# A four-stage graph kernel: 272 of the 784 scatters of its edge sort moved between the gathers of the first two stages

## The chip, the cores and the metric

The kernel runs on one core of a Trainium2 chip. The metric is the device time in microseconds. The kernel before was run three times: median 4982.26 us, from 4979.53 to 4984.9.

## The reference

There are 100,000 nodes with 64 features and 50,000 edges (source, destination, type, weight). Four graph layers follow one another, each with a residual:

```python
h = relu(layernorm(x)); x = x + sage2(h, src, dst)            # two SAGE layers
h = relu(layernorm(x)); x = x + segment_sum(h[dst], src)      # summed over the other end
h = relu(layernorm(x)); x = x + rgcn(h, src, dst, edge_type)  # 8 relations and a self loop
h = relu(layernorm(x)); x = x + segment_sum(h[src] * edge_weight, dst)
```

A SAGE layer is `h @ W_self + (segment_sum(h[src], dst) / degree) @ W_neigh + b`. The second layer sums by source, the other ones by destination. So the edges are needed in two orders: sorted by destination (table 0) and sorted by source (table 1).

## The kernel before

The kernel runs in blocks, each closed by a barrier of all engines: `load_weights`, `place_edges`, and then `phase` five times, as A, B, C, D and E.

`place_edges` sorts the edges. The 50,000 edges stand as 128 partitions x T = 392 columns. For each of the two orders (a = 0, 1) VectorE and TensorE count, column by column, at which place each edge belongs (`heat`, `rank`, `climb`). After each group of G = 8 columns (NG = 49 groups) VectorE writes the row numbers of both orders with one instruction (L399) and raises `rowed`. GpSimd waits for it and sends, for each column and each order, one indirect DMA (L150): it writes 128 rows, one from each partition, from `load[a]` to their places in the table `placed_dst` or `placed_src` in HBM. A row of table 0 has 5 words of 4 bytes, one of table 1 has 3. Beside it the same stage computes the layer norm and the first matrix products of all nodes. After the 49 groups VectorE works out which slot of the main loop handles which block of nodes (`slots`, up to L475). When all 784 scatters have landed, SyncE loads both tables back to `edges[0]` and `edges[1]` (L135), and the block ends.

`phase` is a main loop over slots; a slot is three chunks of 128 sorted edges that go to one block of 512 nodes. GpSimd gathers the feature rows of all T columns of edges (L675), one indirect DMA a column of 128 edges, in 49 groups of 8:

```python
for g in range(NG):
    for c in range(g * G, g * G + G):
        nc.gpsimd.indirect_dma_start(out=far[:, c, 0:D], ...).then_inc(gathered[g % U], 16)
    if g > 0:
        pool.wait_ge(gathered[(g - 1) % U], ((g - 1) // U + 1) * 16 * G)
        pool.sem_inc(landed, 1)
```

`far` holds all columns, so no gather waits for a buffer. The VectorE loop (`steps`) handles U = 4 slots a round. Its spread (L858) of the first slot of round r waits until `landed` is at least r + 2. The signal after the last group (`FREED`) frees all later rounds. In each slot VectorE also builds the placing matrix (L849), adds the sum of TensorE (L918) and, in A and B, averages and adds the node's own part (L935, L943), and in B the residual (L954). SyncE fetches the blocks of nodes (L657), ScalarE stores the results. A and B read `edges[0]`; C is the only one that reads `edges[1]`, and D and E read `edges[0]` again.

Of the kernel before, what the change touches and what calls it, by code (L numbers as in the profile page):

```python
# [11 lines left out]
G = 8  # L12
# [11 lines left out]
PC = 16  # L24
NP = NB * BLK // (128 * PC)
FREED = 1024
FAR = 1.0e6
EPS = 1e-5
ROUND = float(3 << 22)
fp32, i32, bf16 = mybir.dt.float32, mybir.dt.int32, mybir.dt.bfloat16  # L30
ALU, ACT, AX = mybir.AluOpType, mybir.ActivationFunctionType, mybir.AxisListType
assert NP == NG and NB * BLK % (128 * PC) == 0 and 128 * T >= E and SMAX + LEAD + U <= SROOM <= 128 * J and NBP <= 256


def tensors(nc, ctx):
# [28 lines left out]
def place_edges(nc, io, keepers):  # L64

    with ExitStack() as ctx:
# [11 lines left out]
        typ, wgt = sb("typ", [128, T], i32), sb("wgt", [128, T])  # L78
        tmp_i = sb("tmp_i", [128, 4, T], i32)
        blk = [sb(f"blk{a}", [128, T]) for a in range(2)]  # L80
        load = [sb(f"load{a}", [128, T, PW[a]]) for a in range(2)]
        lo, hi = sb("lo", [128, 2, T], bf16), sb("hi", [128, 2, T], bf16)
        lo_hot, hi_hot = [sb(f"lo_hot{a}", [128, T, LO], bf16) for a in range(2)], [sb(f"hi_hot{a}", [128, T, HI], bf16) for a in range(2)]
        cnt, cum, start = (sb(n, [LO, 2, HI]) for n in ("cnt", "cum", "start"))
# [3 lines left out]
        junk = [sb(f"junk{a}", [128, NBP]) for a in range(2)]  # L88
        pos = sb("pos", [128, 2, T])
        pos_i, low_i, high_i = (sb(n, [128, 2, G], i32) for n in ("pos_i", "low_i", "high_i"))  # L90
        row = sb("row", [128, 2, T], i32)
        s_i, e_i, first_i = (sb(n, [128, NB + 1], i32) for n in ("s_i", "e_i", "first_i"))
        first, nwin, stretched, nslot, shifted, floor_, slot0, slot1 = (
            sb(n, [128, NB]) for n in ("first", "nwin", "stretched", "nslot", "shifted", "floor", "slot0", "slot1"))
# [26 lines left out]
        @block.sync  # L121
        def _(sp):
            for raw_t, name in zip((*raw, typ, wgt), ("dst", "src", "etype", "ew")):
                sp.dma_start(raw_t[:, :], io[name].rearrange("(p t) -> p t", t=T)).then_inc(loaded, 16)

            def load_x(b):
                until(sp, centred, b)
                sp.dma_start(x0[:, :, :].rearrange("p c d -> p (c d)"), x_v[bass.ds(b, 1), :, :].rearrange("b p w -> (b p) w")).then_inc(x_in, 16)

            load_x(0)  # L130
            with sp.Fori(1, NP) as b:
                load_x(b)
            sp.wait_ge(scattered, 1)
            for a in range(2):
                sp.dma_start(edges[a][:, 0:T, :].rearrange("p t w -> p (t w)"),  # L135
                             io["tab"][a].rearrange("(p t) w -> p (t w)", t=T)).then_inc(edges_in, 16)
            sp.wait_ge(edges_in, 32)

        @block.gpsimd
        def _(pool):  # L140
            nc.gpsimd.iota(iota_i[:, :], pattern=[[1, NBP]], base=0, channel_multiplier=0).then_inc(iota_made, 1)
            nc.gpsimd.iota(pidx_i[:, :], pattern=[[128, J]], base=0, channel_multiplier=1).then_inc(iota_made, 1)
            for g in range(NG):
                pool.wait_ge(rowed, g + 1)
                if g >= 4:
                    pool.wait_ge(sent[g % 4], (g // 4) * 16 * 2 * G)
                for c in range(G):
                    t = g * G + c
                    for a in range(2):
                        nc.gpsimd.indirect_dma_start(  # L150
                            out=io["tab"][a], out_offset=bass.IndirectOffsetOnAxis(ap=row[:, a, t:t + 1], axis=0),
                            in_=load[a][:, t, :], in_offset=None).then_inc(sent[g % 4], 16)
            for k in range(4):
                pool.wait_ge(sent[k], ((NG - 1 - k) // 4 + 1) * 16 * 2 * G)
            pool.sem_inc(scattered, 1)

        @block.tensor
# [125 lines left out]
        def _(dve):  # L283
# [96 lines left out]
            def ranks(g, final=False):  # L380
                for c in range(G):
                    t = g * G + c
                    for a in range(2):
                        rank(a, c, t)
                        if not (final and c > 0):
                            heat(a, (c - 1) % G, t + G - 1)
                    if c in norm_at:
                        norm_at[c](g)

                for a in range(2):  # L390
                    dve.wait_ge(ranked[a], g * G + G)
                    dve.sem_inc(row_steps, 1)
                now = pos[:, :, bass.ds(g * G, G)]
                v.tensor_copy(pos_i[:, :, :], now).then_inc(row_steps, 1)
                dve.wait_ge(row_steps, g * 5 + 3)
                v.tensor_scalar(low_i[:, :, :], pos_i[:, :, :], 127, None, ALU.bitwise_and).then_inc(row_steps, 1)
                v.tensor_scalar(high_i[:, :, :], pos_i[:, :, :], 7, None, ALU.logical_shift_right).then_inc(row_steps, 1)
                dve.wait_ge(row_steps, g * 5 + 5)
                v.scalar_tensor_tensor(out=row[:, :, bass.ds(g * G, G)], in0=low_i[:, :, :], scalar=float(T), in1=high_i[:, :, :],  # L399
                                       op0=ALU.mult, op1=ALU.add).then_inc(rowed, 1)  # L400

            def slots(a):

# [86 lines left out]
def phase(nc, io, keepers, tag, a, rows_of, h_of, x_of, weights, bias, x_to, h_to,  # L490
          degrees=False, weighted=False, relational=False, sage=False, norm=True, edge_norm=False, chained=False):

    with ExitStack() as ctx:
# [62 lines left out]
        turn_made, turn_out = S("turn_made"), S("turn_out")  # L556
        taken, primed = sem(q("slot_taken")), sem(q("primed"))
        gathered, landed = S("gathered"), sem(q("landed"))
        if edge_norm:
            edge_total, edge_centred, edge_squared, edge_varied, edge_rooted, edge_inverse, edge_scaled = (  # L560
                sem(q(n)) for n in ("edge_total", "edge_centred", "edge_squared", "edge_varied", "edge_rooted", "edge_inverse", "edge_scaled"))
# [66 lines left out]
        def store(eng):  # L628

            def stage(n, u, r):  # L630
                b = eng.value_load(ids[0:1, 1, bass.ds(n, 1)], min_val=0, max_val=NB + U - 1)  # L631
                until(eng, added[u] if chained else mixed[u], r + 1)
                if bias:
                    for k in range(2):
                        eng.dma_start(view(io[h_to[k]])[bass.ds(b, 1), :, :].rearrange("b p w -> (b p) w"), made[:, u, k, :]).then_inc(stored[u], 16)
                for t, src in () if bias else ((x_to, xn), (None if norm else h_to, hn)):
                    if t is not None:
                        eng.dma_start(view(io[t])[bass.ds(b, 1), :, :].rearrange("b p w -> (b p) w"), src[:, u, :]).then_inc(stored[u], 16)
            return stage
# [11 lines left out]
        @block.sync  # L651
        def _(sp):
            def fetch_block(t, dst, arrived, used, first_only=False):
                def stage(n, u, r):
                    b = sp.value_load(ids[0:1, 3 if first_only else 0, bass.ds(n, 1)], min_val=0, max_val=NB + U)
                    until(sp, used[u], r)
                    sp.dma_start(dst[:, u, :], view(io[t])[bass.ds(b, 1), :, :].rearrange("b p w -> (b p) w")).then_inc(arrived[u], 16)  # L657
                return stage

            own_ahead, x_ahead = lead if relational else 5, 8 if chained else norm_lead + 3  # L660
            steps(sp, [*([(fetch_block(h_of, hb, own_in, turn_out if relational else whole, relational), own_ahead)] if own else []),
                       *([(fetch_block(x_of, xb, x_in, summed if chained else mixed, chained), x_ahead)] if x_of else []),
                       *([(store(sp), 0)] if relational else [])])
            if relational:
                land(sp, stored, n_out, 0)
            if own:
                land(sp, own_in, 1, own_ahead)
            if x_of:
                land(sp, x_in, 1, x_ahead)

        @block.gpsimd
        def _(pool):
            for g in range(NG):
                for c in range(g * G, g * G + G):
                    nc.gpsimd.indirect_dma_start(  # L675
                        out=far[:, c, 0:D], out_offset=None, in_=io[rows_of][0:NB * BLK, :],
                        in_offset=bass.IndirectOffsetOnAxis(ap=edges[:, c, 0:1].bitcast(i32), axis=0)).then_inc(gathered[g % U], 16)
                if g > 0:
                    pool.wait_ge(gathered[(g - 1) % U], ((g - 1) // U + 1) * 16 * G)
                    pool.sem_inc(landed, 1)  # L680
            pool.wait_ge(gathered[(NG - 1) % U], ((NG - 1) // U + 1) * 16 * G)
            pool.sem_inc(landed, FREED)

# [420 lines left out]
def build(nc, io):  # L1104
    with ExitStack() as ctx:
        def sb(name, shape, dt=fp32):
            return ctx.enter_context(nc.sbuf_tensor(name, shape, dt))

        for name in ("Y0", "S0", "Y1", "S1", "X1", "X2", "H4", "X3"):
# [5 lines left out]
            "base": [sb(f"base{a}", [128, SROOM]) for a in range(2)],  # L1115
            "ids": [sb(f"ids{a}", [1, 4, SROOM], i32) for a in range(2)],
            "iters": [sb(f"iters{a}", [128, 1], i32) for a in range(2)],
            "edges": [sb(f"edges{a}", [128, NCH, PW[a]]) for a in range(2)],
            "sage0": sb("w_sage0", [128, 2, 2, D]), "sage1": sb("w_sage1", [128, 2, 2, D]), "own": sb("w_own", [128, 2, 2 * D]),
            "w_rel": sb("w_rel", [128, REL // 2, D]), "ones3": sb("ones3", [3, 128], bf16),  # L1120
# [45 lines left out]
```

## Time and profile before

| | |
|---|---|
| median of three runs | 4982.26 us |
| profiled execution | 4981.34 us |
| its span | 4979.4 us |
| place stage (with the weights) | 0 to 1137 us |
| stage A | 1137 to 1934 us |
| stage B | 1935 to 2652 us |
| stages C, D, E | 2654 to 4979 us |

The profile is of one execution. An engine is said to be busy while it runs an instruction; for GpSimd and an indirect DMA this is the time in which the DMA is issued, not that in which its data moves. The stage borders are read from the timeline, at the first operation of a stage.

### The profile page before, as it was taken

The numbers are of one execution on the slowest core, as the hardware profiler recorded it, in microseconds if no ns is written. First come the engines' busy times: TensorE is split into PE (matmuls) and PEld (weight loads), VectorE is DVE, ScalarE is ACT, GpSimd is POOL, SyncE is SP. The second block draws the span as 40 slices with busy tenths as digits, with TensorE's granted clock in tenths as the row PEclk, the third lists the DMA queues.
The fourth block names the chain that finished last, engine by engine and source line by source line (L and its number), as shares of the span: only waits on it lengthen the run. The fifth ranks groups of instructions, "written<-read, shape, count | busy, mean of one in ns | idle before, by whom it ended". The sixth has DMA issues, their size and how long they took to land. (4 is left out here: it accounts for less than half of the span.)

```text
span 4979.4 us, 97838 instructions
## 1 busy us (share of the span) xinstructions
PE 3453.4 (69%) x16161; PEld 2468.7 (50%) x16161; DVE 3885.6 (78%) x9615; ACT 1457.2 (29%) x3623; POOL 3016.6 (61%) x2754
## 2 busy tenths in 40 slices
PE   4888888605888886555553666565799999556667
PEld 3444444303555554333332444444688888445455
DVE  6888888715777776888886888888688888567777
ACT  1222222101222221000002555555233333155555
POOL 2777777777777403888855777500777730077771
PEclk9777777658999998899997888989899999889999
DMA  1222222103444433555543444433344443334443
GB/s 40 91 89 90 90 91 90 65 2 100 132 131 131 120 108 97 140 141 141 140 133 85 125 125 127 118 101 108 88 127 128 128 115 103 98 91 117 114 116 105
DMA packets 536134, 533.24 MB, mean 107 GB/s; under 512 B 107762, under 2 KB 485618, under 8 KB 536052
## 3 DMA queue, kind: packets, MB, share of 16 engines
q1 hardware_dynamic: 255284, 252.16, 16.5%
q10 hardware_dynamic: 192960, 214.26, 12.4%
q0 software_dynamic: 87808, 66.01, 8.0%
q14 instruction: 64, 0.52, 0.0%
q8 instruction: 18, 0.29, 0.0%
HBM read 288.61 MB, written 243.43 MB: 107 GB/s over the span
## 5 line engine op out<-in xcount | busy, mean ns | idle before, releaser
L675 POOL DMA_INDIRECT far<-Y,edges x784 | 941.5, 1201 | 498.0 <-POOLq L47 259.7
L675 POOL DMA_INDIRECT far<-X,edges x784 | 844.0, 1076 | 622.7 <-POOLq L47 384.3
L675 POOL DMA_INDIRECT far<-H,edges x392 | 429.5, 1096 | 416.0 <-POOLq L47 296.8
L701 PE MATMUL B_ps_sum<-B_spread,B_place 128*128 128x256 f32 x1278 | 359.8, 422 | 360.7 <-DVE B_place L849 224.5
L150 POOL DMA_INDIRECT placed_dst<-load,row x392 | 399.9, 1020 | 189.6 <-issue 119.2
L701 PE MATMUL A_ps_sum<-A_spread,A_place 128*128 128x260 f32 x1278 | 333.3, 397 | 243.0 <-DVE A_spread L858 139.4
L701 PEld LDWEIGHTS B_ps_sum<-B_spread,B_place 128*128 128x128 f32 x1278 | 243.8, 205 | 476.7 <-DVE B_place L849 300.1
L150 POOL DMA_INDIRECT placed_src<-load,row x392 | 400.1, 1021 | 119.6 <-issue 119.6
L349 DVE SCALAR_TENSOR_TENSOR junk<-iota,blk,acc 128x208 f32<-128x208 f32 x784 | 332.4, 425 | 156.6 <-PE acc L211 134.2
L699 PE MATMUL C_ps_sum<-C_xb,ident 128*128 128x256 f32 x418 | 169.1, 492 | 342.0 <-DVE C_spread L858 227.9
L701 PEld LDWEIGHTS A_ps_sum<-A_spread,A_place 128*128 128x128 f32 x1278 | 226.9, 191 | 313.4 <-issue 231.8
L701 PE MATMUL C_ps_sum<-C_spread,C_place 128*128 128x256 f32 x1254 | 369.6, 440 | 0.0
L701 PE MATMUL E_ps_sum<-E_spread,E_place 128*128 128x256 f32 x1278 | 313.6, 382 | 0.0
L701 PE MATMUL D_ps_sum<-D_spread,D_place 128*128 128x256 f32 x1278 | 313.5, 382 | 0.0
L701 PEld LDWEIGHTS C_ps_sum<-C_spread,C_place 128*128 128x128 f32 x1254 | 285.8, 228 | 54.0
L191 PE MATMUL rows<-w_sage,turned 128*128 128x256 f32 x784 | 302.1, 522 | 0.0
L699 PE MATMUL E_ps_sum<-E_xb,ident 128*128 128x256 f32 x426 | 146.4, 425 | 222.3 <-DVE E_spread L858 125.6
L209 PE MATMUL acc<-block_hot,not_before 128*128 128x208 bf16 x782 | 230.3, 310 | 94.3 <-DVE junk L349 85.6
L811 ACT ACTIVATE A_made<-A_ps_mix 128x512 f32<-128x512 f32 x209 | 124.8, 597 | 579.4 <-PE A_ps_mix L723 579.4
L699 PEld LDWEIGHTS C_ps_sum<-C_xb,ident 128*128 128x128 f32 x418 | 79.4, 226 | 416.9 <-issue 411.9
L701 PEld LDWEIGHTS E_ps_sum<-E_spread,E_place 128*128 128x128 f32 x1278 | 245.0, 192 | 34.0
L759 ACT ACTIVATE E_apart<-iota,E_rel 128x128 f32<-128x128 f32 x645 | 211.8, 391 | 140.3 <-issue 74.9
(250 smaller groups left out, 8228.6 us busy)
## 6 DMA issues: line engine op xcount, KB each, us to landing
D_hb<-H SPq DMA_DIRECT2D x216, 128.0 KB
E_xb<-X SPq DMA_DIRECT2D x216, 128.0 KB
A_hb<-S SPq DMA_DIRECT2D x213, 128.0 KB
B_hb<-S SPq DMA_DIRECT2D x213, 128.0 KB
D_xb<-X SPq DMA_DIRECT2D x213, 128.0 KB
B_xb<-in_x SPq DMA_DIRECT2D x212, 128.0 KB
C_xb<-X SPq DMA_DIRECT2D x212, 128.0 KB
Y<-A_made ACTq DMA_DIRECT2D x208, 128.0 KB
```

What stands on the lines that cost most here:

```text
L150: nc.gpsimd.indirect_dma_start(out=io["tab"][a], out_offset=bass.IndirectOffsetOnAxis(ap=row[:, a, t:t + 1], axis=0), in_=load[a][:, t, :] ...
L191: mm = nc.tensor.matmul(out[:, k * 256:(k + 1) * 256], turned0[:, 2 * q + k, :], keepers["sage0"][:, :, :, :].rearrange("p c s d -> p (c s ...
L209: nc.tensor.matmul(acc[a][:, 0:NBP], not_before[:, :], hot[a][:, (c - 1) % G, :], start=False, stop=True, skip_group_check=True)
L349: v.scalar_tensor_tensor(out=junk[a][:, :], in0=iota[:, :], scalar=blk[a][:, bass.ds(t, 1)], in1=acc[a][:, 0:NBP], op0=ALU.is_equal, op1=A ...
L675: nc.gpsimd.indirect_dma_start(out=far[:, c, 0:D], out_offset=None, in_=io[rows_of][0:NB * BLK, :], in_offset=bass.IndirectOffsetOnAxis(ap ...
L699: nc.tensor.matmul(p[:, 0:W], ident[:, :], xb[:, u, :], start=True, stop=False)
L701: mm = nc.tensor.matmul(p[:, 0:sums], place[:, u % held, k, :], spread[:, u % 2, k, :, :].rearrange("p c d -> p (c d)"), start=(k == 0 and ...
L759: d = nc.scalar.activation(apart[:, u % 2, k, :], iota[:, 0:128], ACT.Abs, bias=rel[:, u, k:k + 1])
L811: nc.scalar.activation(made[:, u, :, :].rearrange("p s (c d) -> p c s d", d=D), ps_mix[u % 2][:, :].rearrange("p (c s d) -> p c s d", s=2, ...
```

## The change

All 392 scatters of table 0 stay in the place stage, and so do 120 of the 392 of table 1 (`EARLY`: two or three with each group). The other 272 are sent by GpSimd in A and B, 136 in each, two or three behind each group of gathers (`LATE`). For that the row numbers of table 1 are kept in a buffer of their own (`src_row`) past the place stage, and the rows to be scattered stand in `edges[1]` itself. So each group has two instructions for the row numbers instead of one. The place stage now loads table 0 alone. Table 1 is loaded by SyncE at the end of B, behind its last block fetch and a wait for B's scatters. Ahead of its last signal GpSimd waits for all scatters of the stage.

```diff
+EARLY = [g * 120 // NG for g in range(NG + 1)]
+LATE = {"A": [EARLY[NG] + g * 136 // NG for g in range(NG + 1)], "B": [EARLY[NG] + 136 + g * 136 // NG for g in range(NG + 1)]}
...
-        load = [sb(f"load{a}", [128, T, PW[a]]) for a in range(2)]
+        load, row = [sb("load0", [128, T, PW[0]]), keepers["edges"][1][:, 0:T, :]], [sb("row0", [128, T], i32), keepers["src_row"]]
...
             sp.wait_ge(scattered, 1)
-            for a in range(2):
-                sp.dma_start(edges[a][:, 0:T, :].rearrange("p t w -> p (t w)"),
-                             io["tab"][a].rearrange("(p t) w -> p (t w)", t=T)).then_inc(edges_in, 16)
-            sp.wait_ge(edges_in, 32)
+            sp.dma_start(edges[0][:, 0:T, :].rearrange("p t w -> p (t w)"), io["tab"][0].rearrange("(p t) w -> p (t w)", t=T)).then_inc(edges_in, 16)
+            sp.wait_ge(edges_in, 16)
...
+            in_flight = [0] * 4
             for g in range(NG):
                 pool.wait_ge(rowed, g + 1)
                 if g >= 4:
-                    pool.wait_ge(sent[g % 4], (g // 4) * 16 * 2 * G)
-                for c in range(G):
-                    t = g * G + c
-                    for a in range(2):
+                    pool.wait_ge(sent[g % 4], in_flight[g % 4])
+                for a, columns in ((0, range(g * G, g * G + G)), (1, range(EARLY[g], EARLY[g + 1]))):
+                    for t in columns:
                         nc.gpsimd.indirect_dma_start(
-                            out=io["tab"][a], out_offset=bass.IndirectOffsetOnAxis(ap=row[:, a, t:t + 1], axis=0),
+                            out=io["tab"][a], out_offset=bass.IndirectOffsetOnAxis(ap=row[a][:, t:t + 1], axis=0),
                             in_=load[a][:, t, :], in_offset=None).then_inc(sent[g % 4], 16)
+                in_flight[g % 4] += 16 * (G + EARLY[g + 1] - EARLY[g])
...
-                v.scalar_tensor_tensor(out=row[:, :, bass.ds(g * G, G)], in0=low_i[:, :, :], scalar=float(T), in1=high_i[:, :, :],
-                                       op0=ALU.mult, op1=ALU.add).then_inc(rowed, 1)
+                for a in range(2):
+                    made = v.scalar_tensor_tensor(out=row[a][:, bass.ds(g * G, G)], in0=low_i[:, a, :], scalar=float(T), in1=high_i[:, a, :],
+                                                  op0=ALU.mult, op1=ALU.add)
+                made.then_inc(rowed, 1)
...
+            if tag == "B":
+                for k in range(U):
+                    sp.wait_ge(scattered[k], 16 * sum(LATE[tag][g + 1] - LATE[tag][g] for g in range(k, NG, U)))
+                sp.dma_start(keepers["edges"][1][:, 0:T, :].rearrange("p t w -> p (t w)"), io["tab"][1].rearrange("(p t) w -> p (t w)", t=T)).then_inc(edges_in, 16)
+                sp.wait_ge(edges_in, 16)
...
                 if g > 0:
                     pool.wait_ge(gathered[(g - 1) % U], ((g - 1) // U + 1) * 16 * G)
                     pool.sem_inc(landed, 1)
+                if tag in LATE:
+                    until(pool, scattered[g % U], 16 * sum(LATE[tag][b + 1] - LATE[tag][b] for b in range(g % U, g, U)))
+                    for t in range(LATE[tag][g], LATE[tag][g + 1]):
+                        nc.gpsimd.indirect_dma_start(
+                            out=io["tab"][1], out_offset=bass.IndirectOffsetOnAxis(ap=keepers["src_row"][:, t:t + 1], axis=0),
+                            in_=keepers["edges"][1][:, t, :], in_offset=None).then_inc(scattered[g % U], 16)
+            if tag in LATE:
+                for k in range(U):
+                    pool.wait_ge(scattered[k], 16 * sum(LATE[tag][g + 1] - LATE[tag][g] for g in range(k, NG, U)))
             pool.wait_ge(gathered[(NG - 1) % U], ((NG - 1) // U + 1) * 16 * G)
             pool.sem_inc(landed, FREED)
```

## Rows read from the trace of the kernel before

**Rows 1.** The page: span, busy time, share and instructions of engines.

```profile
span 4979.4 us, 97838 instructions
...
PE 3453.4 (69%) x16161; PEld 2468.7 (50%) x16161; DVE 3885.6 (78%) x9615; ACT 1457.2 (29%) x3623; POOL 3016.6 (61%) x2754
```

**Rows 2.** Windows: length, busy time of each engine, TensorE clock, DMA share, GB/s.

```profile
1030.00:1125.00 95.00, 0.00 (x0) 0.00 (x0) 0.00 (x0) 0.00 (x0) 71.93 (x76) 0.50 0.03 2
1165.00:1680.00 515.00, 444.67 (x1833) 297.25 (x1831) 402.22 (x990) 121.74 (x280) 402.85 (x369) 1.00 0.46 130
1965.00:2560.00 595.00, 308.43 (x1095) 208.64 (x1095) 524.34 (x1092) 0.00 (x0) 484.08 (x365) 0.94 0.52 140
```

**Rows 3.** Groups, GpSimd: scatters in 100 to 940, then in 1024 to 1128.

```profile
L150 POOL DMA_INDIRECT placed_dst<-load,row x315 | 324.8, 1031 | 96.1 <-issue 96.1
...
L150 POOL DMA_INDIRECT placed_dst<-load,row x41 | 39.2, 957 | 12.5 <-issue 12.5
```

**Rows 4.** Timeline (start, length, instruction, idle before): VectorE's groups, the stage's end.

```profile
89.28 0.17 DVE L399 SCALAR_TENSOR_TENSOR row<-low_i,high_i 128x16 int32<-128x16 int32 x1
...
941.68 0.17 DVE L399 SCALAR_TENSOR_TENSOR row<-low_i,high_i 128x16 int32<-128x16 int32 x1
941.78 0.40 DVE L404 CAST s_i<-srow 128x197 int32<-128x197 f32 x1
...
1023.27 0.70 DVE L475 COPY base<-rows 128x544 f32<-128x544 f32 x1
...
1127.63 0.96 POOL L150 DMA_INDIRECT placed_src<-load,row  x1 [0.30 <-issue]
1129.82 0.34 SPq L135 DMA_DIRECT2D edges<-placed_dst  x1
...
1137.15 0.22 DVE L999 MEMSET far<- 128x195 f32 x1 [113.17 <-PEq L47]
```

**Rows 5.** Stage A: gathers of 1160 to 1685 as a group, first and last spread.

```profile
L675 POOL DMA_INDIRECT far<-Y,edges x375 | 410.9, 1096 | 114.3 <-issue 109.1 <-DMA far<-Y,edges 5.2
...
1160.28 0.97 DVE L858 TENSOR_TENSOR A_spread<-far,A_hot 128x780 f32 x1 [17.77 <-POOLq L680]
...
1929.50 0.96 DVE L858 TENSOR_TENSOR A_spread<-far,A_hot 128x780 f32 x1
```

**Rows 6.** Stage B: gathers of 1960 to 2560 as a group; single gathers and spreads.

```profile
L675 POOL DMA_INDIRECT far<-Y,edges x369 | 488.6, 1324 | 112.4 <-issue 99.0 <-DMA far<-Y,edges 13.4
...
1955.58 0.94 POOL L675 DMA_INDIRECT far<-Y,edges  x1 [0.30 <-issue]
...
1958.35 0.96 DVE L858 TENSOR_TENSOR B_spread<-far,B_hot 128x768 f32 x1 [19.30 <-POOLq L680]
...
2566.94 1.09 POOL L675 DMA_INDIRECT far<-Y,edges  x1 [0.30 <-issue]
...
2571.60 0.96 DVE L858 TENSOR_TENSOR B_spread<-far,B_hot 128x768 f32 x1
...
2650.07 0.95 DVE L858 TENSOR_TENSOR B_spread<-far,B_hot 128x768 f32 x1
```

**Rows 7.** Timeline of one slot of B: GpSimd, then VectorE.

```profile
2303.30 1.58 POOL L675 DMA_INDIRECT far<-Y,edges  x1 [0.30 <-issue]
2305.19 1.09 POOL L675 DMA_INDIRECT far<-Y,edges  x1 [0.30 <-issue]
...
2304.65 0.47 DVE L918 SCALAR_TENSOR_TENSOR B_agg<-B_agg,keep,B_ps_sum 128x256 f32<-128x256 f32 x1
```

**Rows 8.** The end of B and the start of C; table 1's load, us to landing.

```profile
2649.66 0.33 SPq L657 DMA_DIRECT2D B_xb<-in_x  x1
...
2654.19 0.27 DVE L1006 MEMSET C_agg<- 128x256 f32 x1 [2.50 <-PEq L47]
...
edges<-placed_src SPq DMA_DIRECT2D x1, 588.0 KB, 5.7
```

More of the change, by code:

```diff
@@ L31 @@
 ALU, ACT, AX = mybir.AluOpType, mybir.ActivationFunctionType, mybir.AxisListType
-assert NP == NG and NB * BLK % (128 * PC) == 0 and 128 * T >= E and SMAX + LEAD + U <= SROOM <= 128 * J and NBP <= 256
+assert LATE["B"][NG] == T and NP == NG and NB * BLK % (128 * PC) == 0 and 128 * T >= E and SMAX + LEAD + U <= SROOM <= 128 * J and NBP <= 256
 def tensors(nc, ctx):
@@ L90, in place_edges @@
         pos_i, low_i, high_i = (sb(n, [128, 2, G], i32) for n in ("pos_i", "low_i", "high_i"))
-        row = sb("row", [128, 2, T], i32)
         s_i, e_i, first_i = (sb(n, [128, NB + 1], i32) for n in ("s_i", "e_i", "first_i"))
@@ L145, in _ @@
                 if g >= 4:
-                    pool.wait_ge(sent[g % 4], (g // 4) * 16 * 2 * G)
-                for c in range(G):
-                    t = g * G + c
-                    for a in range(2):
+                    pool.wait_ge(sent[g % 4], in_flight[g % 4])
+                for a, columns in ((0, range(g * G, g * G + G)), (1, range(EARLY[g], EARLY[g + 1]))):
+                    for t in columns:
                         nc.gpsimd.indirect_dma_start(
-                            out=io["tab"][a], out_offset=bass.IndirectOffsetOnAxis(ap=row[:, a, t:t + 1], axis=0),
+                            out=io["tab"][a], out_offset=bass.IndirectOffsetOnAxis(ap=row[a][:, t:t + 1], axis=0),
                             in_=load[a][:, t, :], in_offset=None).then_inc(sent[g % 4], 16)
+                in_flight[g % 4] += 16 * (G + EARLY[g + 1] - EARLY[g])
             for k in range(4):
-                pool.wait_ge(sent[k], ((NG - 1 - k) // 4 + 1) * 16 * 2 * G)
+                pool.wait_ge(sent[k], in_flight[k])
             pool.sem_inc(scattered, 1)
@@ L558, in phase @@
         gathered, landed = S("gathered"), sem(q("landed"))
+        scattered, edges_in = S("scattered"), sem(q("edges_in"))
         if edge_norm:
@@ L1117, in build @@
             "iters": [sb(f"iters{a}", [128, 1], i32) for a in range(2)],
+            "src_row": sb("src_row", [128, T], i32),
             "edges": [sb(f"edges{a}", [128, NCH, PW[a]]) for a in range(2)],
```

## The prediction, made before the changed kernel was run

> **What bounds the kernel now.** I read the page's engine lines first, then the windows stage by stage, then the timeline at the stage borders, because no engine is the bound of the whole: VectorE is busy 78% and GpSimd 61% [rows 1], and which of them sets the end changes from stage to stage.
>
> *Place stage.* VectorE makes row numbers in 49 groups, from 89.28 to 941.68 us, so 852.4 / 48 = 17.76 us a group. It ends its last operation at 1023.27 + 0.70 = 1023.97 us. GpSimd sends 16 scatters a group, each 1.34 us from start to start ((324.8 + 96.1) / 315), which is 21.4 us, more than VectorE's 17.76. So GpSimd falls behind and sends its last scatter at 1127.63 us; VectorE has then waited 113.2 us [rows 3, 4]. In that stretch TensorE and VectorE do nothing [rows 2]. GpSimd bounds this stage.
>
> *Stage A.* VectorE starts its first spread at 1160.28 and the 213th and last at 1929.50: 769.2 / 212 = 3.63 us a slot, 14.51 us a round of four slots. GpSimd sends a gather every (410.9 + 114.3) / 375 = 1.40 us [rows 5], 11.2 us for the eight of a group. One round needs one group, so GpSimd has 3.3 us to spare in each. TensorE is busy 445 of 515 us at its full clock [rows 2] and follows close behind VectorE.
>
> *Stage B.* 691.7 / 212 = 3.26 us a slot, 13.05 us a round. A gather now takes (488.6 + 112.4) / 369 = 1.63 us, 13.03 us a group. GpSimd has nothing to spare: its last gather ends at 2568.03 and the round that needs it (r = 47, slot 188) starts at 2571.60 [rows 6]. Taking the 1.8 us that the sixteenth gather (end 1956.52) needs before the first spread at 1958.35, the cover is 1.8 us.
>
> Why the gathers slow down is seen inside one slot of B: a gather started at 2303.30 runs 1.58 us and ends just after VectorE's operation on PSUM starts at 2304.65; the next takes 1.09 [rows 7]. Without VectorE at work a gather takes 0.94 + 0.30 = 1.25 us [rows 6]. So two fit into a slot of VectorE, and no third.
>
> **The change part by part.**
>
> *Place, fewer scatters.* A group has 8 + 120/49 = 10.45 scatters, at 1.34 us 14.0 us, below VectorE's 17.76. GpSimd keeps up, sends the last 11 after 941.68, at 1.26 us each [rows 3] until about 956, and table 0 is back some 7 us later, 60 us ahead of VectorE's end. VectorE's end at 1023.97 becomes the bound. The one row operation of a group becomes two; the next instruction starts 0.10 us after it [rows 4], so 49 x 0.10 = 4.9 us; bounds 0 (hidden in its waits for TensorE) and 49 x 0.17 = 8.3. The hand-over to the next stage I take as the 2.5 us that VectorE waited between B and C [rows 8]. A then starts at 1023.97 + 4.9 + 2.5 = 1031.4 instead of 1137.15: -105.8 us. Bounds: -112 (no row cost, hand-over 1.3) and -100.
>
> *Stage A.* 136 scatters are added, 136/49 = 2.776 a group, 10.776 issues instead of 8. Their price in A is not shown. It lies between 1.25 us, a gather with VectorE quiet (a scatter there takes 1.26), and 1.40, a gather beside A's VectorE. While VectorE runs a round of 14.51 us, 14.51 / 1.40 = 10.36 issues fit; the remaining 0.41 are sent while VectorE waits, thus at 1.25: 0.52 us a round. From round 0 to round 47 that is 47 x 0.52 = 24.4 us. Two scatters precede the sixteenth gather: 2.5 us at the start. The signal for round 47 comes after the last three scatters: 3.8 us. What follows round 47 (25 slots) is as before. Sum +30.7 us. Bounds: +6 (only the two ends) and 47 x (10.776 x 1.40 - 14.51) + 6.3 = +34; beyond that up to +45 where both ends are slower.
>
> *Stage B.* The same 136 scatters, but here eight issues already fill VectorE's round. All 2.776 come on top. While GpSimd sends them, VectorE has used up its rows and waits for the next group to land, so they cost what an issue costs beside a quiet VectorE, 1.25: the round grows from 13.05 to 16.52 us. 47 x 3.47 = 163.1; with 2.5 at the start and 3.8 at round 47, +169.4. Bounds: from above every issue at 1.63, a round of 17.55 us: 47 x 4.50 + 6.3 = +218. From below every issue at 1.25, a round of 13.47: 47 x 0.42 + 6.3 = +26. The low end has the trace against it, since with VectorE at work no third issue fits into a slot, so I take the middle value, nearest to the upper part.
>
> *What is queued behind.* The new waits on GpSimd are for scatters sent four groups ago and cost nothing: gathers with the same kind of wait show the plain 0.30 us between them. The wait for all scatters stands ahead of the last signal and is in the 3.8 us.
>
> *The table at the end of B.* SyncE's last block fetch is issued at 2649.66, near the end of B, so the load that now follows it is not covered. It lands 5.7 us after its issue [rows 8]: 2650.0 + 5.7 + 1.3 for the hand-over is 2657.0, against C's start at 2654.19 before: +2.8 us. Bounds 0 and 6. C, D and E keep their work.
>
> Sum: -105.8 + 30.7 + 169.4 + 2.8 = +97 us. The profiled execution took 4981.3 us (span 4979.4), 1 us under the median of 4982.3. Forecast 4981.3 + 97 = 5078 us. The same work takes longer because it is moved from 113 us in which only GpSimd worked, to a stage in which GpSimd has 1.8 us of cover.
>
> **The rivals.**
>
> 1. *The scatters fit between the gathers of B* (the other sign). If the slow 1.63 us is only GpSimd being paced by VectorE, more issues could be packed in at 1.25: B +26, A +6, place -112, in all 4981 - 77 = 4904 us. It wins from the point where B grows by less than 105.8 - 30.7 - 2.8 = 72 us, so (72 - 6.3) / 47 = 1.4 us a round, 14.45 us for 10.776 issues or 1.34 us each. For it: the match of 13.03 with 13.05 us. Against: right behind a 1.58 us gather the next starts 0.3 us later and still needs 1.09 [rows 7]; there is no free gap in the trace of B. Chance 6%.
> 2. *The scatters pay the contended price*, A +34, B +218: 4981 + 149 = 5130 us. For it: VectorE does not wait the whole time in which scatters are sent. Chance 10%.
> 3. *The small writes hold up the gathers behind them in the same DMA queue.* A scatter is written about 1.2 us after its issue ends (1128.59, next load issued 1129.82) [rows 4]; if each group of gathers in A and B landed that much later, 94 x 1.2 = 113 us more, 5191 us. Against: 76 scatters in 95 us load the DMA engines by 0.03, so 0.03 x 16 x 95 / 76 = 0.6 us of engine time each, and B's load is 0.52 [rows 2]. Chance 4%. The Trainium skill (DMA: Bandwidth & Descriptors, Specifications) states that below 512 B a transfer becomes a read-modify-write; by that rule this rival is the likelier one, while the 0.03 here speaks against its weight.
> 4. *The scatters slow VectorE.* If each of the 136 of A held VectorE for its 0.96 us, A would grow by another 131 us: 5209. Against: VectorE's slot in B is 3.26 us beside gathers (613.3 / 188) and 3.27 after them (78.5 / 24) [rows 6]. Chance 2%. The Trainium skill (SBUF — State Buffer, Who interferes with whom) states that whichever of the two starts first keeps the shared port pair for the whole instruction and the other blocks; the trace bears out only one direction of it, GpSimd waiting.
> 5. *Place gives back less than it should*, because VectorE's end part after 941.68 gets slower with another neighbour on the machine, or table 0 comes late: half of the gain, 5078 + 50 = 5128. Chance 4%.
>
> **How the numbers follow.** The forecast has 72%, the rivals 6, 10, 4, 2 and 4, and 2% are left for what I do not see. A measurement of this kernel tells about 0.2% (10 us) from no change. Faster by more: rival 1, 6%. Within: 2%, a mix of rival 1 and the forecast. Slower by more: 92%. The range from 5035 to 5135 us reaches over rivals 2 and 5 and down to a round of 15.6 us in B.
>
> **What would show it.** Place: the first gather of A near 1032 us, VectorE and not GpSimd last. A: first to last spread some 25 us longer than 769, with short waits of VectorE for GpSimd's signal. B: 691.7 grows to about 855, VectorE waits about 3.5 us once a round for the signal, the round is 16.5 us. Gathers per us of B rise a little while VectorE waits. C starts some 3 us after what B's last operation would give. I am wrong if rounds of B stay under 14.5 us, or if VectorE's own operations in A are longer.

## The result, and the profile after

The changed kernel took 5061.84 us (median of four runs, 5057.71 to 5078.26), the kernel before 4983.58 us (median of four, 4979.53 to 4985.42). The ratio is 1.0164, interval 1.0144 to 1.0184: slower by 78 us. The profiled execution of the changed kernel took 5063.26 us with a span of 5061.4, which is 82.0 us longer than the span before; the stages below are cut from these two spans.

| us | place | A | B | C, D, E | span |
|---|---|---|---|---|---|
| before | 1137.8 | 797.7 | 719.2 | 2324.8 | 4979.4 |
| after | 1034.6 | 833.4 | 865.2 | 2328.2 | 5061.4 |
| change | -103.2 | +35.7 | +146.0 | +3.4 | +82.0 |
| forecast | -105.8 | +30.7 | +172.2 | 0 | +97 |

In this table a stage goes from its first gather to the first gather of the next one, so the table's load at the end of B belongs to B.

The page, with the engines as in [rows 1] and the two groups of scatters and the spread of B (busy us, mean ns, idle before them):

```profile
span 5061.4 us, 97940 instructions
...
PE 3571.0 (71%) x16161; PEld 2540.2 (50%) x16161; DVE 3898.7 (77%) x9664; ACT 1457.7 (29%) x3623; POOL 3005.6 (59%) x2754
...
L149 POOL DMA_INDIRECT placed_dst<-load,row x392 | 408.8, 1043 | 385.2 <-DVE src_row L400 280.7
L692 POOL DMA_INDIRECT placed_src<-edges,src_row x272 | 283.3, 1042 | 82.9 <-issue 70.1
L875 DVE TENSOR_TENSOR B_spread<-far,B_hot 128x768 f32 x213 | 202.8, 952 | 157.1 <-POOLq L688 150.7
```

VectorE is busy 13 us more than before and GpSimd 11 us less; TensorE's 118 us more are the same 16161 matmuls at a lower clock. None of this is 82 us of work on the path. What grew is idle time, and the last row names it: 150.7 us ahead of B's spreads, ended by GpSimd's signal. In the place stage GpSimd now waits for VectorE (280.7 us).

The end of the place stage, to be held against [rows 4]:

```profile
950.87 0.17 DVE L400 SCALAR_TENSOR_TENSOR row<-low_i,high_i 128x8 int32<-128x8 int32 x1
950.95 0.16 DVE L400 SCALAR_TENSOR_TENSOR src_row<-low_i,high_i 128x8 int32<-128x8 int32 x1
...
964.59 0.96 POOL L149 DMA_INDIRECT placed_src<-edges,src_row  x1 [0.30 <-issue]
967.73 0.34 SPq L135 DMA_DIRECT2D edges<-placed_dst  x1
...
1032.22 0.70 DVE L477 COPY base<-rows 128x544 f32<-128x544 f32 x1
1034.00 0.22 DVE L1016 MEMSET far<- 128x195 f32 x1 [1.08 <-PEq L49]
1034.63 1.27 POOL L683 DMA_INDIRECT far<-Y,edges  x1 [69.08 <-POOLq L49]
```

VectorE's wait of 113.17 us at the border has become 1.08 us, and GpSimd waits 69 us there instead.

Stage A (1060 to 1770) and stage B (1900 to 2640) as groups on GpSimd, beside [rows 5, 6]:

```profile
L683 POOL DMA_INDIRECT far<-Y,edges x376 | 419.5, 1116 | 114.8 <-issue 114.8
L692 POOL DMA_INDIRECT placed_src<-edges,src_row x130 | 137.1, 1054 | 39.6 <-issue 32.9 <-DMA far<-Y,edges 6.7
...
L683 POOL DMA_INDIRECT far<-Y,edges x373 | 455.9, 1222 | 113.8 <-issue 113.5 <-DMA placed_src<-edges,src_row 0.3
L692 POOL DMA_INDIRECT placed_src<-edges,src_row x128 | 132.1, 1032 | 39.0 <-issue 34.1 <-DMA far<-Y,edges 4.9
```

A gather of B now takes (455.9 + 113.8) / 373 = 1.53 us from start to start, where it took 1.63. A scatter takes (132.1 + 39.0) / 128 = 1.34. In A all issues together have 711.0 us for 506, or 1.405 each.

VectorE's waits for GpSimd's signals (us in total, times, longest), L688 for a group and L699 for the last of the stage:

```profile
DVE B_spread L875 <- POOLq L688: 150.7, 47, 22.1
...
DVE A_spread L875 <- POOLq L688: 49.9, 26, 20.5
DVE B_spread L875 <- POOLq L699: 6.4, 1, 6.4
...
DVE A_spread L875 <- POOLq L699: 4.3, 1, 4.3
```

The spreads at the ends of the stages and at round 47:

```profile
1059.87 0.97 DVE L875 TENSOR_TENSOR A_spread<-far,A_hot 128x780 f32 x1 [20.51 <-POOLq L688]
1775.84 0.97 DVE L875 TENSOR_TENSOR A_spread<-far,A_hot 128x780 f32 x1 [4.33 <-POOLq L699]
1861.96 0.97 DVE L875 TENSOR_TENSOR A_spread<-far,A_hot 128x780 f32 x1
1893.68 0.96 DVE L875 TENSOR_TENSOR B_spread<-far,B_hot 128x768 f32 x1 [22.10 <-POOLq L688]
2646.13 0.96 DVE L875 TENSOR_TENSOR B_spread<-far,B_hot 128x768 f32 x1 [6.38 <-POOLq L699]
2724.68 0.95 DVE L875 TENSOR_TENSOR B_spread<-far,B_hot 128x768 f32 x1
```

After the first spread VectorE waits in every round of B, (150.7 - 22.1) / 46 = 2.80 us, and in 25 rounds of A, 29.4 us in all (0.6 a round). Round 47 waits longer, as its signal comes after the last scatters. Without this excess, B has (2646.13 - (6.38 - 2.80) - 1893.68) / 47 = 15.93 us a round, and A (1775.84 - (4.33 - 0.6) - 1059.87) / 47 = 15.15.

One round of B, GpSimd and then VectorE, where [rows 7] showed one slot:

```profile
2306.51 0.98 POOL L692 DMA_INDIRECT placed_src<-edges,src_row  x1 [0.30 <-issue]
2307.79 1.12 POOL L692 DMA_INDIRECT placed_src<-edges,src_row  x1 [0.30 <-issue]
2309.21 1.11 POOL L683 DMA_INDIRECT far<-Y,edges  x1 [0.30 <-issue]
2310.62 1.54 POOL L683 DMA_INDIRECT far<-Y,edges  x1 [0.30 <-issue]
...
2320.40 0.94 POOL L683 DMA_INDIRECT far<-Y,edges  x1 [0.30 <-issue]
2321.65 1.00 POOL L692 DMA_INDIRECT placed_src<-edges,src_row  x1 [0.30 <-issue]
...
2307.11 0.96 DVE L875 TENSOR_TENSOR B_spread<-far,B_hot 128x768 f32 x1 [2.01 <-POOLq L688]
...
2323.20 0.96 DVE L875 TENSOR_TENSOR B_spread<-far,B_hot 128x768 f32 x1 [2.90 <-POOLq L688]
```

While VectorE works through its four slots, gathers take 1.1 and 1.5 us by turns, as before. VectorE then stops for 2.9 us, and the gather sent in that gap (2320.40) takes 0.94. So the wait shortens a gather too, where the forecast of B had left all eight at 1.63. The signal comes no later than before: 1.86 us lie between the end of this gather (2321.34) and VectorE's next spread, and 1.83 us lay between the sixteenth gather and the first spread [rows 6].

The window 1900 to 2640 of B (length, busy time of PE, weight load, DVE, ACT and POOL, TensorE's granted clock, DMA share, GB/s), which answers to the third row of [rows 2]:

```profile
1900.00:2640.00 740.00, 407.09 (x1117) 269.24 (x1116) 539.07 (x1113) 0.00 (x0) 587.25 (x501) 0.78 0.42 115
```

The end of B, beside [rows 8]:

```profile
2724.96 0.34 SPq L670 DMA_DIRECT2D edges<-placed_src  x1
2732.76 0.27 DVE L1023 MEMSET C_agg<- 128x256 f32 x1 [6.46 <-PEq L49]
```

### The profile page after: what moved, and what is told of

Read it like the earlier page. It is cut to its first block and busy times, and to the rows that moved or that the text cites. A ratio compares the mean times of both kernels' runs of the same rounds, so it can differ in the third digit from the quotient of the medians.

```text
span 5061.4 us, 97940 instructions
## 1 busy us (share of the span) xinstructions
PE 3571.0 (71%) x16161; PEld 2540.2 (50%) x16161; DVE 3898.7 (77%) x9664; ACT 1457.7 (29%) x3623; POOL 3005.6 (59%) x2754
## 5 line engine op out<-in xcount | busy, mean ns | idle before, releaser
L683 POOL DMA_INDIRECT far<-X,edges x784 | 856.6, 1093 | 627.0 <-POOLq L49 388.6
L683 POOL DMA_INDIRECT far<-Y,edges x784 | 911.3, 1162 | 401.6 <-issue 238.4
L718 PE MATMUL B_ps_sum<-B_spread,B_place 128*128 128x256 f32 x1278 | 454.8, 508 | 407.8 <-issue 239.6
L149 POOL DMA_INDIRECT placed_dst<-load,row x392 | 408.8, 1043 | 385.2 <-DVE src_row L400 280.7
L718 PEld LDWEIGHTS B_ps_sum<-B_spread,B_place 128*128 128x128 f32 x1278 | 301.9, 253 | 560.7 <-issue 342.9
L692 POOL DMA_INDIRECT placed_src<-edges,src_row x272 | 283.3, 1042 | 82.9 <-issue 70.1
L875 DVE TENSOR_TENSOR B_spread<-far,B_hot 128x768 f32 x213 | 202.8, 952 | 157.1 <-POOLq L688 150.7
L811 ACT ACTIVATE C_edge_sq<-far 128x512 f32 (+1 forms) x49 | 30.1, 614 | 884.4 <-DVE far L886 884.4
```

The costliest lines, as they stand in the source:

```text
L149: nc.gpsimd.indirect_dma_start(out=io["tab"][a], out_offset=bass.IndirectOffsetOnAxis(ap=row[a][:, t:t + 1], axis=0), in_=load[a][:, t, :] ...
L683: nc.gpsimd.indirect_dma_start(out=far[:, c, 0:D], out_offset=None, in_=io[rows_of][0:NB * BLK, :], in_offset=bass.IndirectOffsetOnAxis(ap ...
L692: nc.gpsimd.indirect_dma_start(out=io["tab"][1], out_offset=bass.IndirectOffsetOnAxis(ap=keepers["src_row"][:, t:t + 1], axis=0), in_=keep ...
L718: mm = nc.tensor.matmul(p[:, 0:sums], place[:, u % held, k, :], spread[:, u % 2, k, :, :].rearrange("p c d -> p (c d)"), start=(k == 0 and ...
L811: nc.scalar.activation(edge_sq[:, :, :], far[:, bass.ds(g * G, G), 0:D], ACT.Square).then_inc(edge_squared, 1)
L875: v.tensor_tensor(spread[:, u % 2, :, :, :], rows, picks, ALU.mult).then_inc(spread_made[u], 1)
```

## The experiments

The first four keep the changed kernel and only deal out table 1's 392 scatters differently between place, A and B. Where a stage has none, its waits for them are left out. Changed, in all four (E, NA and NB stand for the numbers):

```diff
-EARLY = [g * 120 // NG for g in range(NG + 1)]
-LATE = {"A": [EARLY[NG] + g * 136 // NG ...], "B": [EARLY[NG] + 136 + g * 136 // NG ...]}
+EARLY = [g * E // NG for g in range(NG + 1)]
+LATE = {"A": [EARLY[NG] + g * NA // NG ...], "B": [EARLY[NG] + NA + g * NB // NG ...]}
```

E, NA, NB are 256, 136, 0 for the first, 256, 0, 136 for the second, 120, 0, 272 for the third and 120, 272, 0 for the fourth.

**A's scatters alone.**

> The 136 scatters of B go to the place stage (256 there, 136 in A, none in B). My theory, that B has no slack on GpSimd and alone makes the change lose: a place group is 13.2 issues of 1.34 us, 17.7 us, just under VectorE's 17.96, so A still starts near 1035 us; A (first gather to B's first gather) 833 us as in the changed kernel; B 719 us as in the kernel before (first gather to C's first gather), plus some 4 us for the table; in all about 4919 us. Rival, that B's growth comes from something else that the change does to it (TensorE's clock, the later table): B stays above 800 us and the time stays near 5060.

**B's scatters alone.**

> The 136 scatters of A go to the place stage (256 there, none in A, 136 in B). My theory: A 798 us as before, B 865 us as in the changed kernel, in all about 5026 us. Rival, that every scatter costs the same wherever GpSimd sends it between gathers: this run and the one with A alone end at the same time, near 4970.

**All 272 in B.**

> All 272 late scatters in B (5.55 a group, 13.55 issues), none in A. By the forecast's rule (eight issues fill VectorE's round, each further one adds 1.25 us) a round is 13.05 + 5.55 x 1.25 = 19.99 us and the time about 5222 us. By a fixed toll (every issue 1.25 us, plus 2.5 us of blocking that VectorE's four slots cause in a round, as measured in the changed kernel) it is 19.4 us and 5195 us. If every issue pays the contended 1.63 us, 22.1 us and 5320 us.

**All 272 in A.**

> All 272 late scatters in A, none in B. Fixed toll (1.67 us a round in A, every issue 1.25 us): a round of 18.6 us against 14.51 before, A longer by 47 x 4.1 + 14 = 207 us, B as before, in all about 5087 us. If the place of a scatter did not matter it would be as slow as the run with all of them in B.

They ran on one chip, on which the kernel before took 4977.83 us; one run each, so differences of about 10 us say nothing. The stages of the row `before` are those of the profile above (4981.34 us).

| late scatters in A / B | time us | place | A | B |
|---|---|---|---|---|
| before: 0 / 0 | 4977.83 | 1137.8 | 797.7 | 719.2 |
| 136 / 0 | 4914.32 | 1033.6 | 830.3 | 723.3 |
| 0 / 136 | 5009.21 | 1028.7 | 789.5 | 863.9 |
| 0 / 272 | 5170.82 | 1028.3 | 789.8 | 1024.6 |
| 272 / 0 | 5077.27 | 1029.5 | 999.3 | 722.6 |

VectorE's waits in the kernels with B's alone, with all in B and with all in A:

```profile
DVE B_spread L875 <- POOLq L688: 149.7, 47, 22.0
```

```profile
DVE B_spread L875 <- POOLq L688: 302.5, 47, 26.8
```

```profile
DVE A_spread L875 <- POOLq L688: 222.7, 47, 25.3
```

What follows:

- The costs of A and B are separate. B has 863.9 us with its 136 alone and 865.2 with A's beside them; A has 830.3 alone and 833.4 with B's.
- Against the kernel with none in that stage, 136 scatters cost B 863.9 - 723.3 = 141 us (1.03 each) and 272 cost 1024.6 - 723.3 = 301 (1.11 each). In A the same counts cost 830.3 - 789.5 = 41 us (0.30 each) and 999.3 - 789.5 = 210 us (0.77 each). The second 136 of A cost 169 us, 1.24 each: once A's slack is gone, a scatter adds as much there as an issue beside a quiet VectorE takes.
- With 120 in place and 272 late, the two kernels differ only in the stage and by 5170.82 - 5077.27 = 93.6 us. A theory in which a late scatter has one price wherever it stands falls.
- With A's alone, the kernel is 63.5 us faster than before, close to my 4919 us. So A's part of the change pays, and with 136 in each it is B's that turns the whole slower. With all 272 in A and none in B the kernel is slower than before too (5077.27), so B is not the only stage that can be overfilled.
- B's alone took 5009.21 us, 17 less than the 5026 that I had expected. B is as expected (863.9 for 865), but A, with no scatters, took 789.5 us and not 798.

For the 272 in B, the forecast's rule (all scatters on top at 1.25) gives a round of 13.05 + 5.55 x 1.25 = 19.99 us, all issues at the contended 1.63 give 22.1. The rows of that kernel (1880 to 2740, groups on GpSimd; first the groups, then the spread of round 47):

```profile
L683 POOL DMA_INDIRECT far<-Y,edges x359 | 414.8, 1155 | 109.4 <-issue 109.4
L692 POOL DMA_INDIRECT placed_src<-edges,src_row x250 | 261.3, 1045 | 76.4 <-issue 70.6 <-DMA far<-Y,edges 5.8
...
2755.75 0.96 DVE L875 TENSOR_TENSOR B_spread<-far,B_hot 128x768 f32 x1 [12.66 <-POOLq L699]
```

From the first spread (1848.5) it is (2755.75 - (12.66 - 5.99) - 1848.5) / 47 = 19.16 us a round, where 5.99 is the usual wait, (302.5 - 26.8) / 46, and 8 x 1.46 + 5.55 x 1.35 = 19.2 by these groups. The longer VectorE waits, the nearer a gather comes to its 1.25: 1.63 without scatters, 1.53 with 136, 1.46 with 272. A scatter is 1.34, 1.35. So the rule was off in the direction that the changed kernel shows, and the theory of contended issues is excluded by 3 us a round. Nearest is the fixed toll, 1.25 us for every issue and one amount a round on top: it gave 19.4 us and 5195 us for the 272 in B (measured 19.16 and 5170.82), and 18.6 us and 5087 us for the 272 in A (measured (1936.44 - (11.17 - 4.29) - 1059.49) / 47 = 18.51, from the spreads of that kernel, and 5077.27). The toll is not quite fixed. In B it is 13.03 - 8 x 1.25 = 3.0 us with eight issues a round, 15.93 - 13.47 = 2.5 with 10.78 and 19.16 - 16.94 = 2.2 with 13.55.

**The row instruction alone.** The kernel before, with its scatters as they are, and two row instructions for each group:

```diff
-row = sb("row", [128, 2, T], i32)
+row = [sb(f"row{a}", [128, T], i32) for a in range(2)]
...
-v.scalar_tensor_tensor(out=row[:, :, bass.ds(g * G, G)], in0=low_i[:, :, :], ...).then_inc(rowed, 1)
+for a in range(2):
+    made = v.scalar_tensor_tensor(out=row[a][:, bass.ds(g * G, G)], in0=low_i[:, a, :], ...)
+made.then_inc(rowed, 1)
```

> The kernel before with only the row numbers of a group written by two instructions into two buffers instead of one. If the 9 us by which VectorE's place loop ends later in the changed kernel come from it, VectorE's last group ends near 950 us instead of 942; GpSimd, which is behind anyway, still sends its last scatter near 1128 us, so the time does not change (within 0.1%). If they come from the changed pace of GpSimd, VectorE's last group stays near 942 us.

The time is 4983.04 us (10 runs) against 4983.47 (13 runs), ratio 1.0, interval 0.999 to 1.0009: no change in the whole. Inside, two things moved against each other. Its place stage ends later, with the last scatter at 1136.27 us instead of 1127.63, which I had expected to stay:

```profile
950.31 0.24 DVE L400 SCALAR_TENSOR_TENSOR row<-low_i,high_i 128x8 int32<-128x8 int32 x2
...
1136.27 0.96 POOL L150 DMA_INDIRECT placed_src<-load,row  x1 [0.30 <-issue]
...
1146.41 1.26 POOL L677 DMA_INDIRECT far<-Y,edges  x1 [9.19 <-POOLq L47]
...
DVE A_place L851 <- issue: 138.5, 212, 1.7
```

VectorE's last group comes at 950.31 instead of 941.68, as in the changed kernel (950.87). GpSimd's scatters are further apart too, from 100 to 940 us (325.6 + 94.9) / 311 = 1.352 us for those of table 0, where it was 1.336 [rows 3], and the last one is sent 8.6 us later. No run shows why. And A's loop, which nothing of this edit touches, takes 761.0 us from first to last spread, where it took 769.2; the idle time ahead of A's placing matrix is 138.5 us here and 149.1 in the kernel before:

```profile
DVE A_place L849 <- issue: 149.1, 212, 1.7
```

So A's growth in the changed kernel is 35.7 us against the kernel before, but 833.4 - 789.5 = 43.9 us against one with the same row instructions and no scatters in A. (The 41 us above are for the kernel with A's scatters alone, 830.3.)

**Scatters only where there is room.** None in B, most of table 1 in the place stage, the rest in A, behind no group at A's ends; one row instruction as before; table 1 loaded by SyncE at the start of B:

```diff
-EARLY = [g * 120 // NG for g in range(NG + 1)]
-LATE = {"A": [EARLY[NG] + g * 136 // NG ...], "B": [...]}
+EARLY = [g * 308 // NG for g in range(NG + 1)]
+LATE = {"A": [EARLY[NG] + min(max(g - 2, 0), NG - 4) * 84 // (NG - 4) for g in range(NG + 1)], "B": [T] * (NG + 1)}
...
+            if tag == "B":
+                sp.dma_start(keepers["edges"][1][:, 0:T, :]..., io["tab"][1]...).then_inc(edges_in, 16)
             steps(sp, [...])
```

> Scatters only where the profile shows room: 308 of table 1 in the place stage (53 above what keeps pace, sent while VectorE works out the slots), 84 in A from its third to its 47th group (1.87 a group, 9.87 issues against the 10.36 that fit), none in B; one instruction for the row numbers again; table 1 loaded at the start of B. My theory: A starts near 1028 us (110 us earlier), A and B as before, in all about 4873 us, 2.2% faster than before. Rival, that GpSimd gets too late in the place stage or that A grows with each scatter it takes: 20 to 60 us less gain.

The same with two row instructions:

> The same with the two instructions for the row numbers of the change. If they cost VectorE's loop 9 us, this is 9 us slower than the kernel with one (about 4882 us), since VectorE now bounds the place stage; if they are hidden, the same time.

And with 296 in place and 96 in A:

> The kernel with scatters only where there is room, with 12 fewer in the place stage (296) and 12 more in A (96, 2.13 a group, 10.13 issues against the 10.36 that fit). In the first one GpSimd sent its last scatter at 1025.4 us and was the last in the place stage. My theory: 12 x 1.26 = 15 us earlier on GpSimd, so VectorE ends the stage and A starts some 5 us earlier (near 1029 us), A stays at 798 us: 4870 us. Rival, that A is at its limit: A grows by 5 to 10 us and eats it.

| place / A | time us | runs | kernel before us | ratio | interval |
|---|---|---|---|---|---|
| 308 / 84 | 4875.12 | 4 | 4983.47 (13 runs) | 0.9782 | 0.9766 to 0.9799 |
| 308 / 84, two row instructions | 4876.49 | 4 | 4983.47 (13 runs) | 0.9787 | 0.9771 to 0.9804 |
| 296 / 96 | 4872.65 | 4 | 4979.76 (7 runs) | 0.9777 | 0.9757 to 0.9798 |

All three are 2.1 to 2.2% faster than the kernel before, and nearly all of it comes from the place stage. With 308 and 84 the stages are 1034.1, 798.2, 718.0 and 2325.3 us: place -103.7, A +0.5, B -1.2. The table's load at the start of B adds nothing that shows. With two row instructions the time is 1.4 us longer, where I had expected 9: its place stage is 5.8 us longer (1039.9), but its A 8.0 us shorter (790.2). The end of the place stage and the waits of the first of them:

```profile
1025.37 0.96 POOL L149 DMA_INDIRECT placed_src<-edges,rows  x1 [0.30 <-issue]
1025.76 0.70 DVE L475 COPY base<-rows 128x544 f32<-128x544 f32 x1
...
1034.07 1.26 POOL L680 DMA_INDIRECT far<-Y,edges  x1 [7.74 <-POOLq L49]
...
DVE B_spread L872 <- POOLq L685: 19.3, 1, 19.3
...
DVE A_spread L872 <- POOLq L685: 18.1, 2, 17.8
```

In A and B VectorE waits for GpSimd's signals at the first groups alone. GpSimd's last scatter ends when VectorE does, and the load of table 0, which waits for that scatter, then keeps the next stage back by some 8 us. With 12 scatters fewer in place the last one is sent at 1008.24, the first gather at 1022.20, 11.9 us earlier, and 3.7 of it are lost again in A (801.9 instead of 798.2). Half of the 11.9 is the hand-over, 1.07 us of VectorE's waiting instead of 6.98, near the 5 us expected. The other half is VectorE's own end, 1020.49 instead of 1026.46; no run shows why that came earlier. The medians, each against its own runs of the kernel before, do not tell the two apart.

## Why the prediction came out as it did

**The mechanism held.** VectorE and not GpSimd ends the place stage; A grows little, B much, with a wait in each round; all of this is in the rows of after, and the kernels with A's or B's 136 alone show that B's part decides the sign of this change. The forecast of the change was +97 us, measured were +82 by the spans and +78 by the medians. 5061.84 us lies in the range, 16 us below the forecast. That it is so near is in part luck: B was put 27 us too high, and the other terms together 12 us too low. The terms were off by these amounts:

- **Place, -103.2 for -105.8.** VectorE's last group came 9.2 us later instead of 4.9, outside my bound of 8.3. The kernel with only the row instruction changed is late by the same amount (8.6), though the two instructions start only 0.08 us apart, 4 us in 49 groups. In all traces the last group comes at 939.4, 941.7 and 944.2 us with one row instruction and from 944.7 to 951.0 with two, so such an end moves by some 5 us from kernel to kernel anyway, and what is above 4 us can't be put down to the instruction. The hand-over took 1.08 us instead of 2.5. The two errors partly cancel.
- **A, +35.7 for +30.7.** The round is 15.15 us instead of 15.03, 30.1 us over 47 rounds instead of 24.4. The price beside a working VectorE was too low: between the first spread and round 47, 373 of 375 gathers lie in no wait of VectorE, and they are 1.42 us apart, not 1.40. Scatters that fall partly or wholly into a wait do get cheaper (46, 1.29 us); the other 83 cost 1.40. The mean is 1.405 us, and 10.776 x 1.405 = 15.14, near the upper end that I had worked out (+34). The start (+2.7) and round 47 (+3.7) are as forecast, and the 24 slots after it are 1.0 us shorter. Against a kernel with the same row instructions A grew by 43.9 us, just within my far bound of 45.
- **B, the step that was mis-sized: +142.1 for +169.4** (from the first gather to the last spread). I had put 2.776 scatters of 1.25 us on top of an unchanged 13.05, as if a gather went on costing 1.63. It went down to 1.53. Of the 374 gathers between the first spread and round 47, 36 lie wholly in a wait of VectorE and are 1.25 us apart. The other 338 are 1.56 apart, less than 1.63 as well, and they make two thirds of the fall. Perhaps part of what VectorE's four slots take from GpSimd now falls on scatters; this is argued and not shown. The scatters cost more than my 1.25, 1.34 in the mean: 46 wholly in a wait 1.31, 46 partly 1.28, the 37 beside a working VectorE 1.45. By the groups, 8 x 1.527 + 2.776 x 1.337 = 15.93 us a round, against 16.52. A scatter therefore adds (15.93 - 13.05) / 2.776 = 1.04 us net. I had the two ends (every issue at 1.25 or 1.63) and took a value in which only the scatters profit from the wait; the observed mean of 15.93 / 10.776 = 1.48 us lies between them. The waits of 2.80 us a round instead of 3.5 say the same.
- **The table's load at the end of B, +4.0 for +2.8** (last spread to C's first gather, 4.56 us before and 8.56 after). Within bounds; VectorE waits 6.46 us at the border instead of 2.50. With the load at the start of B it is 4.62 us, as before.
- **C, D and E, +3.4 for 0.** In the other nine kernels these stages take 2322.7 to 2326.3 us; the changed kernel's 2328.2 lies 1.9 above them. The others differ by 3.6 us among themselves, so no cost of the change is shown here, and none is ruled out.

The sum: -103.2 + 35.7 + 142.1 + 4.0 + 3.4 = 82.0.

**The rivals.** Place did not give back half of its gain (-103 us). That the scatters fit between B's gathers would have needed 1.34 us an issue; the trace has 1.48 as a mean of all, and the sign is the other one. It was still right in one thing that I had denied: a part of the slow 1.63 is pace set by VectorE and is given back when VectorE waits. The contended price for all (17.55 us a round) is refuted by B and again, by 3 us a round, by the kernel with 272 in B. That the small writes hold up the gathers behind them, by enough to lengthen the round, is refuted by the sum of B's issues, which accounts for the whole round (15.93 by the groups, 15.93 by the spreads) and leaves nothing for late landings; GpSimd's own waits for gathers to land are 4.9 us in 740, where they were 13.4 in 600. The DMA share went from 0.52 to 0.42. The Trainium skill (DMA: Bandwidth & Descriptors, Specifications) has transfers under 512 B done as read-modify-write; whether these were is not visible here, but if so, the round was no longer by it. That scatters slow VectorE is refuted at the size that I had put (+131 us in A). All of VectorE's busy time in A is 612.2 us instead of 605.6, and in B 616.8 instead of 612.4, 618.6 with 272. The spread of B has a mean of 951 ns before, 952 in the changed kernel and 955 with all 272 in B, so it grows by 4 ns, 1 us in 213 of them:

```profile
L858 DVE TENSOR_TENSOR B_spread<-far,B_hot 128x768 f32 x213 | 202.5, 951 | 20.6 <-POOLq L680 20.5
```

```profile
L875 DVE TENSOR_TENSOR B_spread<-far,B_hot 128x768 f32 x213 | 203.4, 955 | 315.2 <-POOLq L688 302.5
```

GpSimd's issues are the ones that lengthen: 1.25 us with VectorE quiet, 1.40 in A, 1.63 in B. The Trainium skill (SBUF — State Buffer, Who interferes with whom) says that VectorE and GpSimd share a port pair and that, in VectorE's two-port modes, the one that comes first keeps it while the other blocks. The trace agrees so far that GpSimd's issues lengthen beside VectorE, while VectorE's spread grows by 4 ns at most; that the ports are the reason, no run here shows.

## What to carry to other kernels

Before work is moved into an engine's gaps, count them stage by stage as issues per round of the engine that sets the pace: here 10.4 fit in A by this count, where 8 were used, and 8 in B, where 8 were used. The count is an upper end: A was as before with 9.87 issues a round and 3.7 us longer with 10.13, in one trace each. The same 136 scatters cost 41 us in A, 141 us in B and nothing in what the place stage has room for, so a split by room (300 in place, two per group in A, none in B) turned +1.6% into -2.2%. When an engine beyond its room makes the other one wait, its own contended price falls: take the mean over all of its issues between the two prices and not the old price plus the new work. Of the rules tried here, the quiet price for every issue plus one toll a round (about 2.5 us in B, 1.7 in A) came nearest.

## What the runs showed of the hardware

- The price of a GpSimd indirect DMA of 128 rows depends on how busy VectorE is. A gather takes 1.25 us with VectorE quiet, 1.40 beside A's loop (1.38 and 1.42 in other kernels), 1.63 beside B's, and in B 1.63, 1.53, 1.46 us as VectorE comes to wait 0, 2.8 and 6.0 us a round. A scatter takes 1.26 with VectorE quiet; in the changed kernel 1.31 wholly within a wait of B, and 1.45 beside VectorE at work there.
- The granted clock of TensorE fell from 0.94 to 0.78 over B's window [rows 2], with TensorE busy 407 of 740 us where it had been busy 308 of 595. Of the two levels, 1.2 and 2.4 GHz, it was thus at the lower one for more of the time in a stage in which it waits more often. In this window VectorE waits 128.6 us for GpSimd's signals and for TensorE at no point that the waits list, so no time of VectorE was lost to the clock in this window.
- A loop of VectorE that no edit touches ran at two paces. A without scatters took 760.9 to 761.2 us from first to last spread in the three kernels with two row instructions, 769.2 in the kernel before; with 84 scatters it took 761.6 with two and 769.6 with one; the place loops of the three ended 3 to 9 us later than that of the kernel before. In the whole the two cancel: ratio 1.0 in the run of the row instruction alone, 1.4 us in the pair with room. I do not know the cause; no run here tells it.
